# q and k parts stored first, stacks of the first block by sequence, key masks split between DMA and VectorE, routing behind the first gating

**Profiler page.** One profiled execution on the slowest core, in us unless ns is written; L12 is line 12 of the kernel. 1 busy time (PEld: TensorE's weight loads), 2 busy tenths in 40 slices (PEclk: granted clock), 3 DMA queues, 4 the chain that ended last, 5 costly groups with the idle time before them and its releaser, 6 DMA issues. The chain is left out here.

```text
span 163.2 us, 3846 instructions; the slowest of 8 cores (158.1 to 163.2 us)
## 1 busy us (share of the span) xinstructions
PE 139.2 (85%) x1490; PEld 100.1 (61%) x1490; DVE 115.3 (71%) x261; ACT 91.2 (56%) x167; POOL 84.2 (52%) x90
## 2 busy tenths in 40 slices
PE   6898719992199999898899988999988999989991
PEld 6777415772167676565567746676755767567760
DVE  4989999944059977947357997777854835555993
ACT  7578932668014553468856855322633366968830
POOL 7589996095007458339645632532730356356630
PEclk9999996998558999999999999999999999999999
DMA  4911394699963012003003736300100000000003
GB/s 152 216 42 21 108 343 86 147 224 222 323 231 100 0 15 81 0 16 98 0 8 103 172 103 163 106 0 0 54 0 0 0 8 4 4 6 0 4 0 129
DMA packets 16655, 13.42 MB, mean 82 GB/s; under 512 B 6655, under 2 KB 14718, under 8 KB 16638
## 3 DMA queue, kind: packets, MB, share of 16 engines
q1 hardware_dynamic: 15630, 10.64, 24.9%
q10 hardware_dynamic: 1008, 2.56, 5.7%
HBM read 9.27 MB, written 3.77 MB: 80 GB/s over the span
## 5 line engine op out<-in xcount | busy, mean ns | idle before, releaser
L537 POOL TENSOR_TENSOR HL<-HID,HH 128x512 fp32r<-128x512 f32 x34 | 43.7, 1285 | 52.5 <-ACT HH L1015 52.5
L1007 ACT ACTIVATE SG<-pR 128x512 f32<-128x512 f32 x34 | 20.2, 597 | 48.9 <-PE pR L633 48.8
L631 PE MATMUL pR<-xh,gu_hi 128*128 128x512 f32 x68 | 32.9, 484 | 4.8 <-DVE HID L1227 4.1
L1227 DVE TENSOR_TENSOR HID<-pR,SG 128x512 f32<-128x512 f32 x34 | 23.5, 690 | 16.1 <-PE pR L633 10.7
L1206 DVE TENSOR_REDUCE NM<-pF 128x4 f32<-128x512 f32 x32 | 20.8, 686 | 11.7 <-PE pF L699 11.7
L1237 DVE TENSOR_TENSOR HID<-HID,pC 128x512 f32<-128x512 f32 x32 | 21.8, 682 | 9.8 <-PE pC L736 9.8
L632 PE MATMUL pR<-xl,gu_hi 128*128 128x512 f32 x68 | 27.9, 411 | 0.0
L633 PE MATMUL pR<-xh,gu_lo 128*128 128x512 f32 x68 | 27.9, 411 | 0.0
L1015 ACT ACTIVATE HH<-HID 128x512 fp32r<-128x512 f32 x34 | 21.5, 633 | 1.4 <-DVE HID L1237 0.3
L1023 ACT ACTIVATE PT<-pF 128x512 f32<-128x512 f32 x32 | 17.4, 596 | 7.4 <-PE pF L793 7.4
L631 PEld LDWEIGHTS pR<-xh,gu_hi 128*128 128x128 f32 x68 | 13.6, 200 | 9.2 <-DVE HID L1227 4.5
(11 more groups left out here) (139 smaller groups left out, 208.6 us busy)
## 6 DMA issues: line engine op xcount, KB each, us to landing
w_raw<-w_experts ACTq DMA_DIRECT2D x6, 384.0 KB, 3.4
KS<-k_dram SPq DMA_DIRECT2D x4, 288.0 KB, 13.0
k_dram<-KP SPq DMA_DIRECT2D x4, 256.0 KB, 4.0
w_raw<-w_experts SPq DMA_DIRECT2D x2, 384.0 KB, 6.2
q_dram<-QP SPq DMA_DIRECT2D x2, 384.0 KB, 4.5
QS<-q_dram SPq DMA_DIRECT2D x1, 768.0 KB, 8.7
KS<-k_dram SPq DMA_DIRECT2D x1, 768.0 KB, 10.3
QS<-q_dram SPq DMA_DIRECT2D x2, 384.0 KB
```

The source lines that it names most:

```text
L537: pool.tensor_tensor(HL[:, n % HH_SLOTS, :], HID[:, n % HID_SLOTS, :], HH[:, n % HH_SLOTS, :].bitcast(f32), ALU.subtract).then_inc(s_hl, 1)
L631: nc.tensor.matmul(dst, hi, m_hi, start=start, stop=False)
L1007: nc.scalar.activation(silu_at(n), gate_bank(n)[:, :], ACT.Silu).then_inc(s_sg, 1)
L1227: v.tensor_tensor(HID[:, n % HID_SLOTS, :], up_bank(n)[:, :], silu_at(n), ALU.mult).then_inc(s_h1, 1)
```

**Starting point.**

- median of 3 runs: 165.21 us (165.18 to 165.79)
- profiled execution: 165.03 us
- its span, slowest core (3): 163.2 us
- spans of the 8 cores: 158.1 to 163.2 us
- mean granted TensorE clock of core 3: 0.959
- busy: PE, VectorE, ScalarE, GpSimd: 139.2, 115.3, 91.2, 84.2 us

**Task.**

```python
b, l, h, w, dh = 32, 256, 16, 64, 8          # rows of 128, 8 cores
xn = layernorm(x)
# attention in a sliding window of 64 keys, initial keys and values before the first row
q, k, v = xn @ Wq.T, xn @ Wk.T, xn @ Wv.T    # (b, l, h, dh)
k_pad, v_pad = concat(last_k_init, k), concat(last_v_init, v)
scores = einsum('blhd,blwhd->blwh', q, k_pad[windows]) * dh ** -0.5
att = einsum('blwh,blwhd->blhd', softmax(scores, axis=2), v_pad[windows]) @ Wo.T
# experts: 32 of width 64, 8 groups of 4; the groups' scores are sums of their best two
s = sigmoid(xn @ gate_w.T); sc = s + gate_bias
gidx = top_k(top_k(groups(sc), 2).sum(-1), 4); tki = top_k(masked(sc, gidx), 8)
combine = 2.5 * s[tki] / sum(s[tki])
routed = sum_e (silu(xn @ w_gate[e].T) * (xn @ w_up[e].T) * combine[e]) @ w_down[e].T
shared = (silu(xn @ sh_gate.T) * (xn @ sh_up.T)) @ sh_down.T
out = x + att + routed + shared
```

**Patch.** The first block's q and k parts are stored ahead of the key-init parts, with the third parts made by VectorE instead of GpSimd. Half of the key masks (KS index 0) are written by DMA, half ahead of these stores and half behind. The stacks of block 0 are loaded one sequence after the other, each with its own semaphore, and TensorE waits for each sequence. The mask steps on GpSimd go ahead of `front_rstd`. VectorE's routing scores and groups move from ahead of the unit loop to behind the gatings of steps 0 and 1, with the later pieces behind those of steps 2 to 5, and the groups' scores are computed in another form (maximum of the six pair sums). `route_parts` goes from step 4 to 6 (behind the weight split of step 5), block 1's values from steps 27 and 28 to 19 and 20, and the router's matmuls ahead of unit 0's up product. ScalarE splits the second chunk of weights ahead of the second parts.

```diff
...
     PARTS_AT = 7
-    COMBINE_AT = 4
+    COMBINE_AT = 6
     HIGH_AT = 1
...
-    V_AT = {3: (0, 0), 4: (0, 1), 27: (1, 0), 28: (1, 1)}
+    V_AT = {3: (0, 0), 4: (0, 1), 19: (1, 0), 20: (1, 1)}
     ROWS_AT = {8: [("c", 0)], 16: [("m", 0)], 30: [("m", 1)]}
...
         SB_ = sb("SB_", [P, NTA, E])
-        pmax = sb("pmax", [P, NTA * NGRP, 2])
-        pmin = sb("pmin", [P, NTA * NGRP, 2])
-        g1 = sb("g1", [P, NTA * NGRP])
-        g2 = sb("g2", [P, NTA * NGRP])
-        g3 = sb("g3", [P, NTA * NGRP])
+        pairs = sb("pairs", [P, NTA * NGRP, 6])
         GS = sb("GS", [P, NTA, NGRP + 4])
...
         s_rowq = sem("query_row_steps")
-        s_kmask = sem("key_mask_stored")
+        s_kmask = sem("odd_key_masks_stored")
+        s_kmd = sem("even_key_masks_stored")
         s_kiz = sem("key_init_cleared")
...
         s_kid = sem("key_init_stored")
-        s_kis = sem("key_init_stacked")
+        s_kis = [sem(f"key_init_stacked{s}") for s in range(SEQ)]
         s_vz = sem("values_zeroed")
...
         s_dve = sem("dve_chain")
-        NSTK = (2 + SEQ, 4)
-        KEY_FILLS = 4
+        NSTK = (3, 4)
+        KEY_FILLS = 2
         NPST = sum(len(rows) for rows in Q_ROWS + K_ROWS)
...
                 return t.rearrange("(h d) r t -> (d r) h t", d=DH)
-            def load_stacks(b, s0, s1):
-
-                own = slice(s0 * L, s1 * L)
-                sem = s_stk[b][s0]
+            def fill_even_masks(h0, h1):
+
+                for rows in (slice(1, ODD_END, 2), slice(ODD_END, P)):
+                    n = len(range(rows.start, rows.stop, rows.step or 1))
+                    sp.dma_start(KS[rows, 0, h0:h1, :, :].rearrange("p h s r -> p (h s) r"),
+                                 maskb[rows, :].rearrange("p (a r) -> p a r", a=1)
+                                 .broadcast_to([n, (h1 - h0) * SEQ, L])).then_inc(s_kmd, 16)
+
+            def load_stacks(b, s):
+
+                own = slice(s * L, (s + 1) * L)
+                sem = s_stk[b][s]
                 keys = stacked(k_dram[b])
...
                     sp.wait_ge(sem, 16 * (NSTK[b] - 2))
-                sp.dma_start(KS[STACK, 1, :, s0:s1, :].rearrange("p h s r -> p h (s r)"),
-                             keys[:, :, own]).then_inc(sem, 16)
-                for s in range(s0, s1):
-                    sp.dma_start(KS[STACK, 0, :, s, WIN:L],
-                                 keys[:, :, s * L:(s + 1) * L - WIN]).then_inc(sem, 16)
-
-            def load_key_init():
-
-                sp.wait_ge(s_kid, 16 * len(sum(K_ROWS, ())))
-                for s in range(SEQ):
-                    sp.dma_start(KS[STACK, 0, :, s, 0:WIN], stacked(ki_dram)).then_inc(s_kis, 16)
+                sp.dma_start(KS[STACK, 1, :, s, :], keys[:, :, own]).then_inc(sem, 16)
+                if b == 0:
+                    sp.dma_start(KS[STACK, 0, :, s, 0:WIN], stacked(ki_dram)).then_inc(s_kis[s], 16)
+                sp.dma_start(KS[STACK, 0, :, s, WIN:L], keys[:, :, s * L:(s + 1) * L - WIN]).then_inc(sem, 16)
             def max_rows(b):
...
             sp.dma_start(bias[:, :], gate_bias.rearrange("(a e) -> a e", a=1).broadcast_to([P, E])).then_inc(s_bias, 16)
+            sp.wait_ge(s_mask, 6)
+            fill_even_masks(0, H // 2)
+            store_parts(0)
+            fill_even_masks(H // 2, H)
+
             sp.wait_ge(s_ki, 4)
...
                 store_rows(ki_dram, kip, a, K_ROWS[a], s_kid)
-            store_parts(0)
             sp.wait_ge(s_kmask, KEY_FILLS)
-            load_key_init()
             sp.wait_ge(s_qfill, 2)
             sp.wait_ge(s_pst[0], 16 * NPST)
-            load_stacks(0, 0, SEQ)
+            sp.wait_ge(s_kid, 16 * len(sum(K_ROWS, ())))
+            for s in range(SEQ):
+                load_stacks(0, s)
             store_parts(1)
...
                 sp.dma_start(QS[M_ROW:M_ROW + 3, :, own], QS[M_ROW + 3:M_ROW + 6, :, own]).then_inc(s_stk[1][s], 16)
-                load_stacks(1, s, s + 1)
+                load_stacks(1, s)
             max_rows(1)
...
             mask_step(odd, 2 * WIN - 1, -2, 1, 2)
-            pool.wait_ge(s_const, 1)
-            pool.wait_ge(s_rowq, 3)
-            pool.wait_ge(s_mask, 3)
-            front_rstd(0)
-            front_rstd(1)
-            pool.wait_ge(s_rstd, NBLK)
             mask_step(top_rows, -1 - first_q, 1, -1, 3)
...
                                base=M_ROW - ODD_END - 1, pattern=[[0, L]], channel_multiplier=-1).then_inc(s_mask, 1)
+            pool.wait_ge(s_const, 1)
+            pool.wait_ge(s_rowq, 3)
             pool.wait_ge(s_mask, 6)
+            front_rstd(0)
+            front_rstd(1)
             pool.wait_ge(s_qkh, 1)
...
             key_init_parts()
-            front_part3(0, 0)
-            front_part3(0, 1)
             weights_low(1)
...
                 split = n % UPC == HIGH_AT and GU_SLOTS <= c < NCH
+
+                if split and n not in ATT_AT:
+                    weights_low(c)
                 if n == COMBINE_AT:
                     route_parts()
-
-                if split and n not in ATT_AT:
-                    weights_low(c)
                 for w in weighted_at[n]:
...
                 if k % (NT * NG // SEQ) == 0:
-                    if b > 0 or s == 0:
-                        pe.wait_ge(s_stk[b][s], 16 * NSTK[b])
-                    pe.wait_ge(s_kis, 16 * SEQ)
+                    pe.wait_ge(s_stk[b][s], 16 * NSTK[b])
+                    pe.wait_ge(s_kis[s], 16)
+                    pe.wait_ge(s_kmd, 64)
                 for i in range(HG):
...
                 gate(n)
+                if n == 0:
+                    front_router()
                 if n in MAX_FROM:
...
                 if n == 0:
-                    front_router()
                     front_qk(1, 0)
...
             front_x(0)
+            front_x(1)
             front_part1(0, 0)
             front_part1(0, 1)
-            front_x(1)
+            weights_high(1)
             front_part2(0, 0)
             front_part2(0, 1)
-            weights_high(1)
             front_router()
...
                               .broadcast_to([P, (h1 - h0) * NT * 2, WIN])).then_inc(s_qfill, 1)
-            def fill_keys(quarter):
-
-                if quarter == 0:
-                    dve.wait_ge(s_mask, 6)
-                heads = H // 2
-                odd, h0 = quarter // 2, quarter % 2 * heads
-                v.tensor_copy(KS[:, odd, h0:h0 + heads, :, :].rearrange("p h s r -> p (h s) r"),
+            def fill_odd_masks(h0, h1):
+
+                dve.wait_ge(s_mask, 6)
+                v.tensor_copy(KS[:, 1, h0:h1, :, :].rearrange("p h s r -> p (h s) r"),
                               maskb[:, :].rearrange("p (a r) -> p a r", a=1)
-                              .broadcast_to([P, heads * SEQ, L])).then_inc(s_kmask, 1)
+                              .broadcast_to([P, (h1 - h0) * SEQ, L])).then_inc(s_kmask, 1)
+
+            def front_part3(i):
+
+                dve.wait_ge(s_p2, i + 1)
+                v.tensor_tensor(part(i, 2), QKF[:, i, :], part(i, 1), ALU.subtract).then_inc(s_p3, 1)
             def front_variance(b):
...
             def route_groups():
-                pairs = flat(SB_).rearrange("p (g a b) -> p g a b", a=2, b=2)
-                v.tensor_tensor(pmax[:, :, :], pairs[:, :, :, 0], pairs[:, :, :, 1], ALU.max)
-                link(v.tensor_tensor(pmin[:, :, :], pairs[:, :, :, 0], pairs[:, :, :, 1], ALU.min))
-                v.tensor_tensor(g1[:, :], pmax[:, :, 0], pmax[:, :, 1], ALU.max)
-                v.tensor_tensor(g2[:, :], pmax[:, :, 0], pmax[:, :, 1], ALU.min)
-                link(v.tensor_tensor(g3[:, :], pmin[:, :, 0], pmin[:, :, 1], ALU.max))
-                link(v.tensor_tensor(g2[:, :], g2[:, :], g3[:, :], ALU.max))
-                link(v.tensor_tensor(GS[:, :, 0:NGRP], g1[:, :].rearrange("p (t g) -> p t g", t=NTA),
-                                     g2[:, :].rearrange("p (t g) -> p t g", t=NTA), ALU.add))
+                four = flat(SB_).rearrange("p (g i) -> p g i", i=4)
+                first, second = four[:, :, 0:2], four[:, :, 2:4]
+                v.tensor_tensor(pairs[:, :, 0:2], first, second, ALU.add)
+                v.tensor_tensor(pairs[:, :, 2], four[:, :, 0], four[:, :, 1], ALU.add)
+                v.tensor_tensor(pairs[:, :, 3], four[:, :, 2], four[:, :, 3], ALU.add)
+                v.tensor_tensor(pairs[:, :, 4], four[:, :, 0], four[:, :, 3], ALU.add)
+                link(v.tensor_tensor(pairs[:, :, 5], four[:, :, 1], four[:, :, 2], ALU.add))
+                link(v.tensor_reduce(GS[:, :, 0:NGRP], pairs[:, :, :].rearrange("p (t g) i -> p t g i", t=NTA),
+                                     AX.X, ALU.max))
             def route_top_groups():
...
             front_low(1)
-            fill_keys(0)
+            fill_odd_masks(0, H // 2)
             front_rest(0, 0)
             front_rest(0, 1)
-            fill_keys(1)
-            fill_keys(2)
-            fill_keys(3)
-            route_scores()
```

(6 more changed lines are left out.)

**Outcome.** Run time went down by 3.7%.

The changed kernel takes 159.44 us (median), the kernel before 165.41 in the same series: a ratio of 0.9633, 95% interval 0.9598 to 0.9667. The profiled execution took 159.35 us. Its slowest core (4) spans 157.4 us where core 3 spanned 163.2, with a mean granted clock of 0.966 for 0.959. Of the 5.8 us, 3.0 are won by the first key maxima and 2.8 behind them.

The account below looks back on a forecast made before the run. The prediction took the kernel as close to TensorE-bound after step 8, with two TensorE stalls before it, of 4.05 and 6.40 us. Sum: 165.2 - 8.8 - 1.0 + 0.4 = 155.8 us, range 152.5 to 159.8.

Parts of the forecast that it names:

- 8.8 us won at the first key maxima: At TensorE's first key maxima: they start near 35.5 us instead of 44.32, which is 8.8 us won.
- Removing the first stall was to win time: TensorE's 4.05 us wait from 19.8 us, after unit 1's up product, should go almost wholly with routing behind the gatings.
- Third parts by 17 us, first gating by 18.7: On VectorE ahead of the interleaved routing: third parts done by 17 us, first gating by about 18.7.
- Loads from 23 us, sequence 0 landed by 31: Block 0's stack loads: start estimated from 23 us instead of 27.50; sequence 0, half the bytes, lands by about 31.
- the key-init stores down as moved out of the way: Parts were to reach DRAM earlier, their stores no longer following the key-init stores at 16.82 us; no separate size given.
- the quiet stretch from 8 to 16 us: Where the mask transfers, some 3 us of added traffic, were mostly to fall.
- VectorE ends last; combine rows 34.5, maxima 35.5: Ahead of the first maxima: VectorE done at 32.1 us, GpSimd's routing parts 2.4, combine rows 34.5, maxima near 35.5.
- One microsecond from the clock: After the first key maxima: TensorE at full clock gives about 1 us more.
- short bursts would be granted the low clock throughout steps 1 to 8: Slower case: steps take 3.8 instead of 2.4 us, maxima past 50, end near 172; chance of slower 0.03.
- 0.4 us lost for contention and the moved values: Allowance of 0.4 us added to the time for GpSimd contention and values moved behind the first attention.

**Why the prediction held within its range, and which of its steps failed.**

The time forecast was 155.8 us, with 152.5 to 159.8 as the range, and 159.44 was measured: the right direction, at the edge of the range, with 6 us won instead of 9.4. The comparisons below use 159.35 us for the changed kernel, the time of its profiled execution.

**Main cause.** The gain comes from loading the first block's stacks by sequence, so that TensorE waits for half of them. With both sequences' stacks loaded and waited for at once, and all else of the change kept, the kernel took 164.26 us, a ratio to the kernel before of 0.9963 (0.9907 to 1.0019) where the changed kernel has 0.9633. The second part is the values of block 1: put back at steps 27 and 28, the kernel took 161.51 us for 159.35.

**Luck in the total.** The forecast had 8.8 us won at the first key maxima and 1 behind them, and 0.4 lost. On the slowest core 2.95 us were won at the maxima (44.32 to 41.37; 4.5 in the median of the cores), and 2.8 behind them, 2.3 of these by the values that were put down as a loss. With the values at their old steps the time, 161.51 us, lies outside the range. So a term of the wrong sign made up for part of a mis-sized one.

**Removing the first stall was to win time.** The stall did go (TensorE waited 4.05 us ahead of unit 2 before, and not at all after). But with the routing put back ahead of the unit loop and a 2.2 us wait there, the kernel took 159.55 us for 159.35, and the combine rows came 0.5 us later. VectorE has the same work ahead of the combine rows in either order. The prediction counted the gain at the first maxima and not at the stall, which was right for the slowest core; it didn't say that the stall by itself is worth so little there. For the average core it is worth more: over all cores the mean span of that kernel was 156.3 us for 154.3, with a low clock behind the stall on four cores of the profiled execution.

**Third parts by 17 us, first gating by 18.7.** This step failed. Third parts began at the median 19.2 us, and core 4 gated first at 21.38. The prediction moved the mask steps and never asked what GpSimd does next: its split of the first expert weights now came at 8.8 us, amid VectorE's normalising, where before the top mask steps stood between. One instruction of the normalising took 1.30 us in place of 0.34, the normalising ended at 11.1 us on five cores, and on all five the clock was low for a stretch between 8.5 and 17.2 us. With the split held back until the normalising was done, it ended at 9.7 us on all eight cores, third parts began at 16.3 and the first gating at 18.05, close to the forecast, and the kernel took 156.77 us. So this cost the change 2.6 us on the metric (1.7 by the ratios, whose intervals just overlap) and 1.0 in the mean of all cores. The low clock is only in part its doing: on two of the five cores it began at 8.5 us, ahead of the split, and one core of the kernel with the split held back had it too.

The Trainium skill, "SBUF — State Buffer", section "SBUF: two separate sides", says that VectorE and GpSimd share one pair of ports as an exclusive lock, which a GpSimd instruction or one of VectorE's in a two-port mode holds to its end, while the other fully blocks. The trace agrees: GpSimd's 1.25 us instruction ends at 10.06 us, and the VectorE instruction of 1.30 us that began at 8.84 ends at 10.14. The same section says that DMA traffic cannot slow an engine's access. The kernel with the split held back agrees: the normalising took its usual time beside a DMA share of 1.05.

**Loads from 23 us, sequence 0 landed by 31.** Both numbers failed. Loads started at the median 28.1 us and at 29.91 on the slowest core, later than the 27.2 and 27.50 of before. The slow normalising is one half of it: with the split held back, loads start at 25.9. The other is the queue. The prediction put the key-init stores down as moved out of the way, but they stood behind 640 KB of masks and the loads wait for them; only the first half of the masks fell in the quiet stretch from 8 to 16 us. With those stores ahead of the second mask half as well, the loads start at 23.4, the forecast's time, and the kernel took 155.70 us. Even then the maxima came 12.4 us behind that start, not 8. Before the change it was 15.3 us, for both sequences; in the changed kernel 9.9, with the split held back 11.4. In these three kernels the earlier the loads of one sequence start, the longer they take: a start 4.7 us earlier brought the maxima only 2.2 us forward. Whether the shorter rows of the stacks by sequence, the weights loaded at the same time, or something else takes the rest was not tried.

**VectorE ends last; combine rows 34.5, maxima 35.5.** The limit was named wrongly for the slowest core: its maxima waited 3.13 us for the stacks, with the combine rows at 37.62. The sum of VectorE's work was sized well, though. With the split held back the combine rows came at 33.8 us, and the maxima only at 37.3.

**One microsecond from the clock.** Partly. The low stretches from 24 us went, and the one at the maxima, 11 to 15 us long on six cores before, was 3 to 7 us on six and gone on two, but a new one between 8.5 and 17.2 us came on five cores. That short bursts would be granted the low clock throughout steps 1 to 8 did not come true: on the slowest core the clock was 1.00 from 20 to 40 us. On the slowest core at most 0.5 us is left for it, once 2.95 for the maxima and 2.3 for the values are taken from the 5.8 won.

**0.4 us lost for contention and the moved values.** The sign was wrong. At steps 27 and 28 the values take turns with the key maxima on the same two PSUM buffers, and TensorE waits twice 0.70 us for ScalarE to empty them. At steps 19 and 20 the first of them, 1.1 us of TensorE work, falls where TensorE otherwise waits 1.09 us for VectorE's last outputs of the first attention. That explains 2.5 us. The stretch between the two attentions grew by 2.3 with the values put back, and the time by 2.2 (3.3 by the ratios).

The parts are not to be added up. Taken back one at a time, the stacks cost 4.9 us, the values 2.2 and the routing 0.2, and the split held back wins 2.6; by the ratios it is 5.5, 3.3, 0.9 and 1.7. The first sum comes to 4.7 and the second to 8.0, where 6.1 were measured. Slowest cores and clock stretches differ from execution to execution, so a single part is known to about 1 us.

**What to carry to other kernels.**

When work is moved on one engine, list what that engine then does earlier, and on which other engine's critical stretch that falls: here a mask step moved ahead let a weight split land on the normalising. When a stage waits for a load, first cut what it waits for to what its first step reads; this was worth more than starting the load sooner. A wait that the profile puts down at one place may be work that a later stage would have waited for anyway: check what the next join waits for before counting it. And where the metric is the slowest of eight cores, look at the mean of all as well: moving the routing changed the first by 0.2 us and the second by 2.0.

**What the runs showed of the hardware.**

- A 128x128 f32 tensor_scalar of VectorE takes 0.34 us alone, 0.76 beside GpSimd's 128x256 tensor_tensor and 1.30 beside its 128x512 one, whose own times hardly change (0.79, 1.25 us). Beside GpSimd's bf16 mask steps before the change it took at most 0.44. In each of these overlaps VectorE's instruction ended 0.08 to 0.09 us behind GpSimd's (8.84 and 8.92, 10.06 and 10.14, 10.74 and 10.83 in the changed kernel; 8.84 and 8.92, 9.44 and 9.52 before), so what an overlap costs is how much of GpSimd's instruction is left when VectorE's starts.
- Cores of one execution with the same program differ by 7.5 us in span (149.9 to 157.4). The shortest had a mean granted clock of 0.998 and no low stretch until the last of its span. When the first weights land decides which core runs into the overlap above: on the three cores that escaped it ScalarE's part of the split, which waits for them, started at 8.71 to 9.11 us, on the other five at 7.60 to 8.40.
- One issue of a stack load held the queue of SyncE for 5.26 us (31.96 to 37.22), and everything behind it with it, while transfers were under way at a DMA share of 0.83. The same load's issue for the second sequence, from 40.22, took 1.84 us.
